# Experts moved between the index and attention stages, with the search for the best keys spread over them

### Which function is being tuned?

```
xn  = layernorm(x)
qr  = rmsnorm(xn @ q_a.T); c_kv, k_pe = split(xn @ kv_a.T)
iq  = rope(qr @ idx_wq.T); ik = rope(layernorm(xn @ idx_wk.T)); iw = xn @ idx_wproj.T / 4
s   = sum over heads of iw[q,h] * relu(iq[q,h] . ik[k])       # index scores, causal
keep = the 128 largest s of each row
q, k, v = from qr @ q_b.T and rmsnorm(c_kv) @ kv_b.T, rope on 64 of 192
attn = softmax(where(keep & causal, q . k * SCALE, -1e9)) @ v @ o_w.T
p, e = top 2 of softmax(xn @ gate), p normalised
ffn  = sum over the two: p * ((silu(xn @ w1[e]) * (xn @ w3[e])) @ w2[e])
out  = x + attn + ffn
```

### Which lines change?

The experts now run between the index stage of batch 1 and the attention of batch 0. Rows are scattered in the index stage of batch 1, and the routing is finished before its heads. Of the 16 rounds for batch 0, two stay in the front of batch 1 and fourteen go behind the units of the first fourteen two-tile blocks. The relu is written back to PSUM. The experts' rows are gathered during the output products and mixed into the tile that is added to them, and the sum goes to the output directly. The ring of split down weights has three places instead of four. Tensors kept for attention are reloaded behind the experts.

```diff
-NDOWN = 4
+NDOWN = 3
-NMIX = 4
+NMIX = 2
+EARLY_ROUNDS = 2
@@ scalar, index_step
-                        act.wait_ge(acc_ok.sem, acc_ok.at(n, ago))
-                        act.activation(relu[:, r, 0:EXT[i]], scores_psum(r, EXT[i]), ACT.Relu).then_inc(relu_ok.sem, relu_ok.step)
+                        act.activation(scores_psum(r, EXT[i]), scores_psum(r, EXT[i]), ACT.Relu).then_inc(relu_ok.sem, relu_ok.step)
@@ vector, front
-                    if b == 1:
-                        find_and_take(0, it * 2, FIRST_TILES)
+                    if b == 1 and it < EARLY_ROUNDS:
+                        find_and_take(0, it, FIRST_TILES)
...
-                    if b == 1:
-                        find_and_take(0, it * 2 + 1, FIRST_TILES)
-                        find_and_take(0, it * 2 + 1, LAST_TILES)
@@ vector, index_step
-                        dve.scalar_tensor_tensor(a, relu[:, r, 0:EXT[i]], iw[:, i, bass.ds(h, 1)], a, ALU.mult, ALU.add).then_inc(acc_ok.sem, acc_ok.step)
-                    if b == 1:
-                        find_and_take(0, hp + ROUNDS // 2, LAST_TILES if u else FIRST_TILES)
+                        dve.scalar_tensor_tensor(a, scores_psum(r, EXT[i]), iw[:, i, bass.ds(h, 1)], a, ALU.mult, ALU.add).then_inc(acc_ok.sem, acc_ok.step)
@@ tensor, index_step
-                        pe.wait_ge(relu_ok.sem, relu_ok.at(n, ago))
+                        pe.wait_ge(acc_ok.sem, acc_ok.at(n, ago))
@@ vector, experts (now before the attention)
+            def best_behind(n):
+                block, c, t = MOE_UNITS[n]
+                slot, width, _, _, _ = MOE_BLOCKS[block]
+                k, at = slot + EARLY_ROUNDS, c * 2 + t
+                if width == 2 and k < ROUNDS:
+                    if at == 0:
+                        find(0, k, 1)
+                    elif at == 2 * NT - 3:
+                        take(0, k, NT - 1)
+                    elif at % 2 == 1:
+                        find(0, k, at // 2 + 2)
+                    else:
+                        take(0, k, at // 2)
+                if width == 2 and k == ROUNDS and at == 0:
+                    end_best(0)
...
+            def moe_step(n):
+                if n + 1 < len(MOE_UNITS):
+                    inner(n + 1)
+                inner_lo(n)
...
+                if split_at(n) is not None:
+                    up_lo(split_at(n))
+                if down_split_at(n) is not None:
+                    down_lo(down_split_at(n))
+                if MOE_UNITS[n][1] == KC - 1:
+                    rows_done(n)
+                best_behind(n)
@@ gpsimd, index_step of batch 1 and experts
+                        if b == B - 1:
+                            scatter(hp * 2 + u, hp, u)
...
+                if tile == UNITS - 1:
+                    pool.wait_ge(wgulo_ok.sem, wgulo_ok.at(NBLK * KC * 2 - 1))
+                    pool.wait_ge(wdnlo_ok.sem, wdnlo_ok.at(NBLK * KC - 1))
+                    for part, there in zip(kept_at, kept_d):
+                        pool.dma_start(part, there[0]).then_inc(kept_in.sem, kept_in.step)
@@ vector, output products
+                def mix(t):
...
+                    dve.scalar_tensor_tensor(xo[:, t, :], g_a[:, t % NMIX, :], gates[:, 0, n:n + 1], xo[:, t, :], ALU.mult, ALU.add).then_inc(first_mix.sem, first_mix.step)
+                    dve.wait_ge(first_mix.sem, first_mix.at(n))
+                    dve.scalar_tensor_tensor(xo[:, t, :], g_b[:, t % NMIX, :], gates[:, 1, n:n + 1], xo[:, t, :], ALU.mult, ALU.add).then_inc(mix_ok.sem, mix_ok.step)
@@ gpsimd, output products
+                def gather(t):
+                    n = b * NT + t
+                    pool.wait_ge(mix_ok.sem, mix_ok.at(n, NMIX))
+                    for k, g in enumerate((g_a, g_b)):
+                        pool.indirect_dma_start(g[:, t % NMIX, :], None, ys_d,
+                                                bass.IndirectOffsetOnAxis(ap=slots[:, k, n:n + 1], axis=0)).then_inc(g_in[t % NMIX].sem, g_in[t % NMIX].step)
@@ scalar, output products
-                    act.dma_start(part_d[b * NT + t], po[:, t, :]).then_inc(part_out.sem, part_out.step)
+                    act.dma_start(out_t[b * NT + t], po[:, t, :]).then_inc(rows_out.sem, rows_out.step)
```

More of the change, by code:

```diff
@@ L248, in build @@
         iotab = place("iotab", [P, NBLK])
+        scores_of = [place(f"acc{b}", [P, OFF[NT]]) for b in range(B)]
         BATCH = cursor[0]
+        TOP = END - NRING * (2 * KD * MC + 2 * D) * 4
         qrT = pair("qrT", [P, KQ, S])
@@ L253, in build @@
         ikT = pair("ikT", [P, S])
[L254 to L260, removed]
+        wi_raw = place("wi_raw", [P, 2, KQ, P])
+        wi = pair("wi", [P, 2, KQ, P])
         REGION = cursor[0]
@@ L326, in build @@
         r_ob = place("r_ob", [P, NSMALL])
-        assert cursor[0] <= WA
-        cursor[0] = REGION
+        rows = place("rows", [P, 2, D])
+        assert cursor[0] <= TOP
+        cursor[0] = BATCH
         qn = pair("qn", [P, S])
@@ L344, in build @@
         oT = place("oT", [P, 2, 512])
-        rows = place("rows", [P, 2, D])
-        cursor[0] = REGION
+        ATTENTION = cursor[0]
+        cursor[0] = BATCH
         oT_raw = place("oT_raw", [P, 2, S])
@@ L369, in build @@
         ye = place("ye", [P, 2, D])
[L370 to L376, removed]
+        cursor[0] = max(cursor[0], ATTENTION, OUTPUT)
+        wh_raw = place("wh_raw", [P, 640])
+        wp_raw = place("wp_raw", [P, KQ, P])
+        wh = pair("wh", [P, 640])
+        wp = pair("wp", [P, KQ, P])
+        assert cursor[0] <= TOP
+        cursor[0] = TOP
+        we = place("we", [P, NRING, 2 * KD * MC + 2 * D])
+        assert cursor[0] <= END
+        cursor[0] = TOP
+        at_qrT = pair("at_qrT", [P, KQ, S])
+        at_ckvT = pair("at_ckvT", [P, S])
+        at_kpT = pair("at_kpT", [P, 2, S])
+        assert cursor[0] <= END
         def projection(c, u, part):
@@ L398, in build, with flat @@
         out_t = io["out"].rearrange("b (t p) d -> (b t) p d", p=P)
-        kept = [t[0][:].rearrange("p a c -> p (a c)") if len(t[0].shape) == 3 else t[0][:] for t in (qrT, ckvT, kpT)]
-        kept += [t[1][:].rearrange("p a c -> p (a c)") if len(t[1].shape) == 3 else t[1][:] for t in (qrT, ckvT, kpT)]
+        def flat(t):
+            return t[:].rearrange("p a c -> p (a c)") if len(t.shape) == 3 else t[:]
+        kept = [flat(t[part]) for part in range(2) for t in (qrT, ckvT, kpT)]
+        kept_at = [flat(t[part]) for part in range(2) for t in (at_qrT, at_ckvT, at_kpT)]
         phase_end = ctx.enter_context(nc.semaphore("phase_end"))
@@ L619, in _ @@
                 barrier(sp, 2 * b)
+                if b == B - 1:
+                    for u in range(2):
+                        sp.dma_start(rows[:, u, :], xn_d[u]).then_inc(row_in[u].sem, row_in[u].step)
                 sp.dma_start(idx_c[:], io["idx_c"]).then_inc(idx_c_in.sem, idx_c_in.step)
@@ L627, in _ @@
                         sp.dma_start(wi_raw[:, u], io["wi"][hp * 2 + u + 2]).then_inc(wi_in[u].sem, wi_in[u].step)
+                        if b == B - 1:
+                            sp.wait_ge(row_sc[u].sem, row_sc[u].at(hp * 2 + 1))
+                            sp.dma_start(rows[:, u, :], xn_d[hp * 2 + u + 2]).then_inc(row_in[u].sem, row_in[u].step)
                 sp.wait_ge(kept_out.sem, kept_out.at((b + 1) * len(kept) - 1))
                 if b == B - 1:
-                    first_weights()
+                    sp.wait_ge(routed.sem, routed.at(0))
+                    expert = expert_of(0)
+                    for c in range(NRING):
+                        chunk_load(0, c, expert)
                 barrier(sp, 2 * b + 1)
+            for block in range(2):
+                rows_load(block)
+            for c in range(NRING, KC):
+                chunk_load(0, c, expert)
+            for block in range(1, NBLK):
+                expert = expert_of(block)
+                for c in range(KC):
+                    if c == 0 and 2 <= block + 1 < NBLK:
+                        rows_load(block + 1)
+                    chunk_load(block, c, expert)
+            first_weights()
+            barrier(sp, 2 * B)
             for b in range(B):
@@ L676, in _ @@
                     sp.wait_ge(oT_out[s].sem, oT_out[s].at(b * H + H - 1))
-                barrier(sp, 4 + 2 * b)
+                barrier(sp, 2 * B + 1 + 2 * b)
+                sp.dma_start(xo[:], io["x"][b].rearrange("(t p) d -> p t d", p=P)).then_inc(xo_in.sem, xo_in.step)
                 with sp.Fori(1, H // 2) as hp:
                     head_loads(hp)
[L682 to L689, removed]
                 if b < B - 1:
                     first_weights()
[L692 to L708, removed]
+                    barrier(sp, 2 * B + 2 + 2 * b)
         @block.scalar
@@ new lines, in inner_hi, with up_hi @@
+            def inner_hi(n):
+                at = n
+                act.wait_ge(hT_full.sem, hT_full.at(at))
+                act.wait_ge(down.sem, down.at(at, 2))
```

(308 more changed lines are left out.)

169 lines of the change are left out of this document (38 added, 131 removed).

### What does the profiler show before the change?

The page is one execution under the profiler, slowest core; times in us unless marked ns, Lnnn a source line. Parts: engine busy times, 40 slices in busy tenths (PEclk is TensorE's granted clock), DMA queues, the critical chain, the costliest instruction groups (busy, mean ns, idle before and its releaser), DMA issues.

```text
span 3480.8 us, 49621 instructions
## 1 busy us (share of the span) xinstructions
PE 3020.3 (87%) x15012; PEld 2517.7 (72%) x15012; DVE 2433.3 (70%) x4261; ACT 1617.1 (46%) x2983; POOL 885.2 (25%) x846
## 2 busy tenths in 40 slices
PE   5687437665999999899999998899999999999993
PEld 4565425554888888678888887688888888888882
DVE  4799979998788887535565552475767675775755
ACT  3344123332555555325555553455555554664551
POOL 4454124342434344323333332000000000000004
PEclk9899657887999999999999999999999999999996
DMA  5200120002111111430000003675766665775746
GB/s 208 90 16 11 47 83 12 9 13 85 54 43 50 46 48 47 173 120 30 25 29 27 29 19 133 263 262 189 266 222 253 235 258 207 261 256 191 267 182 231
DMA packets 94615, 434.05 MB, mean 125 GB/s; under 512 B 10704, under 2 KB 17872, under 8 KB 70800
## 3 DMA queue, kind: packets, MB, share of 16 engines
q1 hardware_dynamic: 77600, 380.19, 30.1%
q0 software_dynamic: 9968, 39.59, 3.0%
q10 hardware_dynamic: 6912, 12.59, 1.0%
HBM read 361.55 MB, written 70.78 MB: 124 GB/s over the span
## 4 chain that ended last, share of the span: by engine, by line
PE 62%; DVE 19%; issue 11%; ACT 2%; POOL 2%; DMA 2%; DVEq 1%; SPq 0%; POOLq 0%; ACTq 0%
PE banks L539 20%; PE banks L541 19%; PE banks L540 19%; DVE acc L1276 6%; DVE m L1134 2%; PE banks L1844 2%; DVE acc L1142 2%; PE banks L1935 2%; DVE PT_lo L1375 1%; DVE turned L1264 1%; DVE probs L1358 1%; DVE scaled L1262 1%; DVE turned L1263 1%; POOL ow_lo L1666 1%; PE banks L1913 1%
## 5 line engine op out<-in xcount | busy, mean ns | idle before, releaser
L1620 POOL TENSOR_SCALAR probs<-probs,rinv 128x128 f32<-128x128 f32 (+6 forms) x224 | 349.1, 1566 | 694.2 <-DVE rinv L1364 694.2
L1165 DVE TENSOR_TENSOR wgu_lo<-we,wgu_hi 128x1024 fp32r<-128x1024 f32 x336 | 395.9, 1220 | 52.5 <-ACT wgu_hi L964 42.0
L950 ACT ACTIVATE sg<-banks 128x256 f32<-128x256 f32 x273 | 105.1, 385 | 512.2 <-PE banks L541 512.2
L964 ACT ACTIVATE wgu_hi<-we 128x1024 fp32r<-128x1024 f32 x332 | 333.8, 1061 | 0.0
L1676 POOL DMA_DIRECT2D ys_d<-ye x39 | 21.2, 542 | 1210.3 <-DVE ye L1467 1210.3
L1358 DVE CUSTOM_DVE_ANT_0 probs<-banks,acc 128x128 f32<-128x128 f32 (+7 forms) x256 | 192.2, 751 | 175.5 <-PE banks L541 175.2
L1455 DVE TENSOR_TENSOR hf<-banks,sg 128x256 f32<-128x256 f32 x273 | 114.7, 420 | 279.4 <-ACT sg L950 279.4
L1276 DVE SCALAR_TENSOR_TENSOR acc<-relu,iw,acc 128x256 f32<-128x256 f32 (+6 forms) x224 | 298.9, 1390 | 10.0 <-ACT relu L808 8.0
L877 ACT ACTIVATE PT_hi<-banks 128x512 fp32r<-128x512 f32 (+3 forms) x384 | 187.6, 489 | 205.5 <-PE banks L1844 204.7
L539 PE MATMUL banks<-ikT_hi,iqT_hi 128*128 128x512 f32 (+3 forms) x352 | 140.5, 399 | 136.1 <-ACT relu L808 134.9
L1375 DVE TENSOR_TENSOR PT_lo<-banks,PT_hi 128x512 fp32r<-128x512 f32 (+3 forms) x384 | 208.0, 550 | 67.3 <-ACT PT_hi L877 66.5
(11 more groups left out here) (288 smaller groups left out, 8648.4 us busy)
## 6 DMA issues: line engine op xcount, KB each, us to landing
we<-in_we SPq DMA_DIRECT2D x168, 1536.0 KB, 6.7
oT_d<-oT SPq DMA_DIRECT2D x64, 256.0 KB, 2.0
oT_raw<-oT_d SPq DMA_DIRECT2D x32, 512.0 KB, 3.4
wh_raw<-in_wh SPq DMA_DIRECT2D x32, 320.0 KB, 2.9
xs_d<-zero SPq DMA_DIRECT2D x13, 768.0 KB, 9.2
ys_d<-ye POOLq DMA_DIRECT2D x39, 256.0 KB, 4.5
ow_raw<-in_ow SPq DMA_DIRECT2D x32, 256.0 KB, 3.5
wi_raw<-in_wi SPq DMA_DIRECT2D x32, 192.0 KB, 2.4
```

Source lines behind the costliest of these rows:

```text
L964: act.activation(wgu[0][:, chunk % 2, half, :], we[:, r, half * UP_HALF:half * UP_HALF + UP_HALF], ACT.Copy).then_inc(wguhi_ok.sem, wguhi_ ...
L1165: dve.tensor_tensor(wgu[1][:, q, half, :], we[:, r, half * UP_HALF:half * UP_HALF + UP_HALF], plain(wgu[0][:, q, half, :]), ALU.subtract). ...
L1620: pool.tensor_scalar(a, a, rinv[:, i:i + 1], None, ALU.mult).then_inc(p_norm.sem, p_norm.step)
```

### How fast was the old version?

| what | us |
|---|---|
| profiled execution, its own time | 3482.6 |
| its span | 3480.8 |
| index of batch 0, 120 to 345 us: VectorE busy | 212.64 of 225 |
| front of batch 1, 345 to 500 us: VectorE busy | 134.82 of 155 |
| index of batch 1, 500 to 815 us: VectorE busy | 303.90 of 315 |
| index of batch 1: TensorE busy | 207.84 of 315 |
| attention of batch 0, 870 to 1420 us: TensorE busy | 533.44 of 550 |
| experts, 2217 to 3398 us: TensorE busy | 1180.60 of 1181 |

### What was expected?

VectorE was taken as the limit in the index stages, TensorE in the experts. Gains of 43 + 55 + 105 + 52 less 15 us make 240 us, giving 3240 us, range 3180 to 3295.

### Faster or slower?

Run time went down by 4.0%.

The changed kernel takes 3341.44 us (median of 4 runs, 3340.33 to 3341.7) against 3480.53 us; the ratio is 0.9599, interval 0.9582 to 0.9615. It is 139 us faster, where 240 us were forecast, and lies above the range.

A forecast was written before the change was run, and what follows sets the result against it.

The forecast's parts named there:

- Relu in PSUM, batch 0: Index stage of batch 0: accumulation 5.7 us a head instead of 9.9, a head 11 us instead of 13.7; 43 us off.
- Index stage of batch 1: All eight search rounds leave it, GpSimd scatters rows: a head from 19 us to about 12, 105 us off.
- Front of batch 1: Six of eight search rounds, 11.5 us each, leave this stretch, VectorE busy 134.82 of 155 us: about 55 us off.
- Search behind the experts: Fourteen rounds, 160 us of VectorE, go behind the experts, where TensorE sets the pace; order of work may cost 15 us.
- The ends: Savings after the last expert store, before the experts and in masking, less new loads, reloads and stores: net 52 us off.
- The mix at the end: Kernel's end: everything after the last expert store goes, 59 us off; last stores newly cost 10 us.
- the way from experts to attention: Behind the experts, before attention of batch 0: reloading the kept tensors newly costs 25 us.
- The gap between output products and experts: Between output products and experts in the kernel before: this gap goes, 35 us off.
- one way to a slower kernel: Find and take stall TensorE over 1 us in each of 273 units, relu in PSUM gains nothing: about 3500 us; slower 0.03.

### Why the gain was forecast too large

The kernel became faster by 139 us, because the index stages and the front lost VectorE work that bounded them, and the separate mix at the end went; it did not gain the forecast 240 us, because in the index stage of batch 1 the order of waits on SyncE, which in this kernel only issues transfers, made a ring of 17.15 us a head. With the index weights issued ahead of SyncE's wait for the row scatter, and nothing else altered, the kernel took 3261.18 us, 80.3 less than the changed kernel, and a head 10.8 us.

- **Relu in PSUM, batch 0: right.** The forecast was 43 us from an accumulation that GpSimd no longer holds up; the stage lost 42.1 us. The accumulation of a head was put at 5.7 us; its seven widths measured 6.2 in sum. With the relu of batch 0 alone put back into SBUF the kernel took 39.9 us more, and 896 columns 2217 ns instead of 1151. The Trainium skill, page "SBUF — State Buffer", section "Who interferes with whom", says that a VectorE instruction with two SBUF inputs contends with a GpSimd instruction that reads SBUF. The trace agrees: with one input in PSUM both are shorter (2215 to 1151 ns, and 1704 to 1292 ns for GpSimd's sum).
- **Index stage of batch 1: the step that failed.** The forecast said that with eight rounds of the search gone a head falls from 19 to about 12 us "with GpSimd now scattering rows", 105 us (seven on 16 heads would be 112). It counted what engines do, and GpSimd's scatter as work; it didn't follow SyncE, whose program waits for that scatter between two weight loads. VectorE's work did fall, by 120 us, but it became idle time: 26.1 us came out. The turn went scatter, SyncE's wait, weight load, ScalarE's split of the weights, GpSimd, next scatter. With the wait one step later the stage took 207.8 us, 108 less than before the change, so the mechanism and its size were right for a stage without the ring.
- **Front of batch 1: right in kind, 12 us too large.** Six rounds fewer took 64 us off VectorE (134.82 to 71.06 us) and 42.9 us off the time. At the forecast's own 11.5 us a round six rounds are 69 us, of which it credited 55 without saying how. VectorE's idle time grew from 20 to 41 us: that much of the rounds had run while the stage waited for something else.
- **Search behind the experts: nearly free.** 15 us of stalls were feared. VectorE took 153.6 us more there and was 80% busy; TensorE stayed busy for over 99% of the stretch, and the experts took 4.7 us more.
- **The ends: 35 us instead of 52.** The mix at the end went nearly as forecast (59.3 to 3.7 us), and the way from experts to attention cost 21.6 us for the forecast 25. The gap between output products and experts was mis-sized at 35 us: that is about the stretch from GpSimd's last operation (2180.8 us) to the experts' first matmul (2214.7), in which TensorE still worked, and between matmuls it was 15.7. And attention and output products of batch 0 became 18.7 us longer, which wasn't foreseen: the first gathers were issued behind 6 MB of reloaded tensors, one took 23.56 us to land, VectorE stood at the mix that needed it, and GpSimd, which waited 19.47 us for that mix to free a buffer, came late to the split of output weights that ended an 11.82 us wait of TensorE. With the reload spread behind the later gathers the stage was 16.9 us shorter and the kernel 11.7. Whether the gathers stood in GpSimd's queue or shared full DMA engines stays open.

The forecast named one way to a slower kernel: over 1 us of stall in each of the 273 expert units, and nothing from relu in PSUM. Neither came: the experts took 4.7 us more in all, and the relu in PSUM was worth 42.1 us in batch 0. Attention and output products of batch 1 took 6.4 us more. Of these, 3.7 lie in TensorE's wait for GpSimd's first split of output weights (10.4 instead of 6.7 us), ahead of which GpSimd now issues four gathers; the rest stays open.

### What carries over to other kernels?

When work moves into a stage, follow the engine that only issues transfers too: a wait put between two of its loads can close a ring over four engines, and the stage then shows no busy engine but one period that repeats. Before pricing a stage by its busiest engine, walk the chain of one iteration round to where it started. An accumulation in SBUF beside a working GpSimd is worth a look at its time by width: if it doesn't follow width, moving one operand to PSUM may free both engines.

### What did the runs show of the hardware that was not expected?

The hold-up cuts both ways: GpSimd's 512-column sum took 1702 to 1704 ns beside an SBUF accumulation and 1292 beside a PSUM one. ScalarE's relu of 1024 columns cost the same into PSUM as into SBUF (1008 and 1006 ns), so the move cost it nothing. VectorE took 19% more work in the experts' stage (816.91 to 970.51 us) without TensorE slowing by more than 0.4%. And a gather of 256 KB, issued behind 6 MB of loads on the same engine, took 23.56 us to land while the DMA engines moved 406 GB/s; two 256 KB loads that SyncE issued in the same time took 15.0 us in the median, where that of all 32 of their kind is 3.6. Without the reload ahead of it the gather no longer ended VectorE's wait; what was left, 6.82 us, belonged to the input rows.
